# Local attention: the V projection in front of the next Q/K projection, probability transposes ahead of the scores

**Profiler page.** One profiled execution on the slowest core, in us unless ns is written; L12 is line 12 of the kernel. 1 busy time (PEld: TensorE's weight loads), 2 busy tenths in 40 slices (PEclk: granted clock), 3 DMA queues, 4 the chain that ended last, 5 costly groups with the idle time before them and its releaser, 6 DMA issues.

```text
span 955.4 us, 21625 instructions
## 1 busy us (share of the span) xinstructions
PE 867.7 (91%) x8575; PEld 702.2 (73%) x8575; DVE 707.0 (74%) x1082; ACT 609.7 (64%) x1342; POOL 552.2 (58%) x303
## 2 busy tenths in 40 slices
PE   5899999998999999999879987999999999789872
PEld 4787877776888888888666765888888888656551
DVE  5657566658999999999625559899999999335775
ACT  2243443444788888887757746888887888656550
POOL 3615455517777767776406567767776776126663
PEclk9799999999999999999989999999999999989996
DMA  7200100101212221211100001221222111100001
GB/s 244 59 1 23 34 24 1 23 1 34 46 36 46 46 47 35 47 36 36 35 1 17 7 1 45 47 46 35 46 46 47 36 36 36 24 1 1 22 23 44
DMA packets 28852, 33.77 MB, mean 35 GB/s; under 512 B 6312, under 2 KB 17490, under 8 KB 28498
## 3 DMA queue, kind: packets, MB, share of 16 engines
q1 hardware_dynamic: 26866, 29.91, 13.0%
q10 hardware_dynamic: 1888, 2.49, 0.8%
HBM read 9.05 MB, written 2.10 MB: 12 GB/s over the span
## 4 chain that ended last, share of the span: by engine, by line
PE 76%; DVE 11%; issue 4%; ACT 4%; POOL 3%; DMA 0%; POOLq 0%; ACTq 0%; DVEq 0%
PE ps L1346 7%; PE ps L1467 6%; PE ps L1433 6%; PE ps L1413 6%; PE ps L1370 5%; PE ps L1337 5%; PE ps L1339 4%; PE ps L1338 4%; PE ps L1397 3%; PE ps L1693 3%; PE ps L1689 3%; PE ps L1690 2%; PE ps L1364 2%; PE ps L824 2%; PE ps L1723 2%
## 5 line engine op out<-in xcount | busy, mean ns | idle before, releaser
L1173 POOL TENSOR_TENSOR qkr<-rc,rs 128x1024 f32<-128x1024 f32 x64 | 152.2, 2379 | 114.7 <-DVE qkn L1291 113.0
L1175 POOL TENSOR_TENSOR rn<-ss,mhalf 128x16 f32<-128x16 f32 x64 | 186.3, 2911 | 28.2 <-DVE ss L1313 27.2
L1200 ACT ACTIVATE prb<-ps,nmx 128x128 f32<-128x128 f32 x512 | 138.7, 390 | 1.0 <-DVE nmx L1262 0.9
L1192 ACT ACTIVATE pT<-ps 128x512 f32<-128x512 f32 x128 | 77.8, 608 | 68.9 <-PE ps L1346 68.9
L1277 DVE TENSOR_TENSOR rc<-ps,tcos 128x1024 f32<-128x1024 f32 x64 | 78.3, 1224 | 27.1 <-PE ps L1339 26.9
L1337 PE MATMUL ps<-wqkv_main,hT_rest 128*128 128x512 f32 x192 | 88.3, 460 | 4.1 <-ACT sq L1232 4.1
L1262 DVE TENSOR_REDUCE nmx<-ps 128x4 f32<-128x512 f32 x128 | 82.2, 684 | 11.7 <-PE ps L1370 11.7
L1291 DVE TENSOR_TENSOR qkn<-qkr,rn 128x1024 f32<-128x1024 f32 x64 | 85.7, 1338 | 5.9 <-POOL rn L1175 5.8
L1346 PE MATMUL ps<-ident,prb 128*128 128x128 f32 x512 | 84.6, 289 | 2.4 <-ACT oT L1214 1.4
L1467 PEld LDWEIGHTS ps<-VA,pT 128*64 128x64 f32 x1024 | 65.0, 138 | 23.2 <-issue 22.6
L1283 DVE TENSOR_TENSOR rs<-ps,tsin 128x512 f32<-128x512 f32 x128 | 81.8, 681 | 0.0
(11 more groups left out here) (199 smaller groups left out, 2249.4 us busy)
## 6 DMA issues: line engine op xcount, KB each, us to landing
VA<-VB SPq DMA_DIRECT2D x128, 130.0 KB, 2.3
hT<-XS SPq DMA_DIRECT2D x32, 128.0 KB, 2.3
out<-VB SPq DMA_DIRECT2D x8, 256.0 KB, 2.3
XS<-in_L_ffn_wqkv SPq DMA_DIRECT2D x2, 768.0 KB, 4.3
xin<-in_L_attn_x SPq DMA_DIRECT2D x3, 512.0 KB, 3.9
rel_q<-in_c_rel ACTq DMA_DIRECT2D x1, 1024.0 KB, 7.7
XS<-in_c_rot SPq DMA_DIRECT2D x1, 1024.0 KB
w<-in_L_ffn_w SPq DMA_DIRECT2D x1, 682.0 KB
```

The lines of the kernel that those rows point to most:

```text
L1173: nc.gpsimd.tensor_tensor(qkr[:], rc[:], rs[:], ALU.add).then_inc(add_r, 1)
L1175: nc.gpsimd.tensor_tensor(rn16[:, j % 2, :], ss16[:, j % 2, :], mhalf[:], ALU.pow).then_inc(rn_r, 1)
L1200: last = nc.scalar.activation(prb[:, j % 2, k, :], ps[:, BS + f, h * P:(h + 1) * P], ACT.Exp, bias=nmx[:, k:k + 1])
```

**Starting point.**

| | before |
|---|---|
| median time, 3 runs | 953.98 us (952.45 to 954.03) |
| profiled execution, its own time | 957.23 us |
| its span | 955.4 us |
| mean granted TensorE clock | 0.971 |
| busy: TensorE / VectorE / ScalarE / GpSimd | 91% / 74% / 64% / 58% |
| chain that ended last, TensorE's share | 76% |
| busy in 340 to 400 us: TensorE / VectorE / ScalarE / GpSimd | 60.0 / 55.3 / 49.1 / 42.0 of 60 us |

**Task.**

```python
h = shift_token(x)
q, k, v = split(h @ wqkv)              # to 8 heads of 64
q = l2norm(q) * qs;  k = l2norm(k) * ksc
q, k = rotary_xpos(q, k)
sim = einsum('bhwid,bhwjd->bhwij', bq * 8, look_around(bk))
attn = softmax(where(mask, -max, sim))
o = einsum('bhwij,bhwjd->bhwid', attn, look_around(bv))
x = x + o @ wo
```

**Patch.** On TensorE the second half of the probability transposes moves ahead of the scores, and the V projection moves from between these transposes and the value products to the end of the step, directly ahead of the next step's Q/K projection. On ScalarE the copy of V into `VB` moves from ahead of the exponentials to the start of the next step, ahead of the copy `oT`; it is for the same tile as before. No instruction is added or removed.

```diff
--- before.py
+++ after.py
@@ -1209,6 +1209,13 @@
                 j = t + 5
                 if j % TC == 0 and j < end:
                     shifted_main(b, j)
+                j = t + 2
+                if 0 <= j < end:
+                    act.wait_ge(v_mm, cnt(b, j, 1, 1))
+                    if due(cnt(b, j - 2, 2)):
+                        act.wait_ge(pv_mm, cnt(b, j - 2, 2))
+                    v = ps[:, BV, :].rearrange("p (h d) -> p h d", h=H)
+                    nc.scalar.activation(VB[:, j % 4, :, 0:DH], v, ACT.Copy).then_inc(v_r, 1)
                 if t >= 0:
                     act.wait_ge(ot_mm, cnt(b, t, 1, 1))
                     nc.scalar.activation(oT[:], ps[:, BP, :].rearrange("p (m n) -> p m n", n=P), ACT.Copy).then_inc(ot_r, 1)
@@ -1233,13 +1240,6 @@
                 j = t + 1
                 if 0 <= j < end:
                     keep_pT(b, j, 1)
-                j = t + 3
-                if 0 <= j < end:
-                    act.wait_ge(v_mm, cnt(b, j, 1, 1))
-                    if due(cnt(b, j - 2, 2)):
-                        act.wait_ge(pv_mm, cnt(b, j - 2, 2))
-                    v = ps[:, BV, :].rearrange("p (h d) -> p h d", h=H)
-                    nc.scalar.activation(VB[:, j % 4, :, 0:DH], v, ACT.Copy).then_inc(v_r, 1)
                 j = t + 2
                 if 0 <= j < end:
                     exps(b, j)
@@ -1433,24 +1433,14 @@
                         last = nc.tensor.matmul(ps[:, BV, 0:P], wo[:, l, m, :], oT[:, m, :],
                                                 start=(m == 0), stop=(m == INNER // P - 1))
                     last.then_inc(wo_mm, 1)
+                j = t + 1
+                if 0 <= j < end:
+                    transpose_probs(b, j, 1)
                 j = t + 2
                 if 0 <= j < end:
                     if t < 0:
                         scores_ready(b, j)
                     scores(b, j)
-                j = t + 1
-                if 0 <= j < end:
-                    transpose_probs(b, j, 1)
-                j = t + 3
-                if 0 <= j < end:
-                    if due(cnt(b, max(t + 1, 0))):
-                        pe.wait_ge(x1_r, cnt(b, max(t + 1, 0)))
-                    if due(cnt(b, j)):
-                        pe.wait_ge(v_r, cnt(b, j))
-                    if l == 0 and t == -3:
-                        pe.wait_ge(exp_r, FIRST + B * NT)
-                        pe.wait_ge(gs_r, FIRST + 4 * B)
-                    project(j, BV, 2).then_inc(v_mm, 1)
                 j = t + 1
                 if 0 <= j < end:
                     pe.wait_ge(v_r, cnt(b, j, 1, 1))
@@ -1468,6 +1458,16 @@
                                                         pT[:, 4 * f + h, w * W:(w + 1) * W], val[:, j % 4, 2 * h + f, :],
                                                         start=True, stop=True)
                         last.then_inc(pv_mm, 1)
+                j = t + 3
+                if 0 <= j < end:
+                    if due(cnt(b, max(t + 1, 0))):
+                        pe.wait_ge(x1_r, cnt(b, max(t + 1, 0)))
+                    if due(cnt(b, j)):
+                        pe.wait_ge(v_r, cnt(b, j))
+                    if l == 0 and t == -3:
+                        pe.wait_ge(exp_r, FIRST + B * NT)
+                        pe.wait_ge(gs_r, FIRST + 4 * B)
+                    project(j, BV, 2).then_inc(v_mm, 1)
 
             loops(pe, "pe", step)
```

**Outcome.** New time over old: 1.0285, so slower.

The changed kernel takes 983.23 us (median of 4 runs, 982.28 to 984.29) against 954.0 us before (median of 4 runs, 952.45 to 962.48). The medians lie 29 us apart; the ratio of the runs is 1.0285, interval 1.0248 to 1.0322, which is 27 us, and the spans of the two profiled executions, 982.3 and 955.4 us, differ by 27 us as well.

A forecast was written before the change was run, and what follows sets the result against it. The prediction took the loop from the transposes of `on` through scores, maxima and `on` as the bound: about 0.27 us for each of some 60 full steps, 16 us, on 954 us gives 970 us, range 959 to 981 us.

The forecast's parts named there:

- the hand-over: Between the end of `on` and its transposes on TensorE: semaphore and first weight load, taken as 0.06 to 0.2 us.
- TensorE's sum stays: TensorE, busy 60.0 of 60 us at 7.85 us a tile: no instruction is removed, so its total work is unchanged.
- The loop as what would set the step: Transposes of `on`, scores, maxima, sum of squares, `on`, transposes again: lengthened, 0.2 to 0.35 us later a tile; slower 0.87.
- The loop's slack: From the end of `on` (394.19) to its transposes (394.45): 0.26 us to spare, out of which semaphore and first weight load come.
- The size of the addition to the loop: Second half of the probability transposes, now ahead of the scores: the maxima start 0.41 us later.
- the bank that ScalarE must empty first: Probability transposes reuse a bank ScalarE empties at 389.30, which TensorE now wants at 389.37: up to 0.13 us more.
- Fill and drain: Outside the full steps: may return one or two microseconds.
- VectorE's idle 0.46 us ahead of the rotation: VectorE's wait before the rotation: cannot help, since it now turns up in front of the maxima.
- V's move as harmless: V projection on TensorE: its old place behind the scores and its new place both lie outside the loop.
- The strongest way to the other side: V beside Q/K shortens turns (about 0.1 us each), slack hides 0.41 us: 0.1 us less a step, 948 us; faster 0.07.

**Why the kernel became slower, and where the prediction was right or wrong.**

The main cause: a loop across two engines sets the step of the changed kernel. It runs from TensorE's transposes of the divided outputs `on` through the scores to VectorE's row maxima, sum of squares and division, and back to the transposes of `on`. Before the change TensorE's own work set the step at 7.85 us, and the loop had 0.20 us of slack beyond the 0.06 us that the hand-over takes. The second half of the probability transposes, put ahead of the scores, lengthened the loop by 0.69 us, so a plain step became 8.33 us. The 28 full steps of each layer took 25.7 us longer together, 0.46 us each (every fourth step was 7.97 us before and lost less), of the 27 us between the two profiled executions. When the 1.21 us reduction of squares was taken out of the loop on VectorE, with TensorE's and ScalarE's new order kept, the kernel took 958.94 us against 957.21 us and a plain step 7.92 us. That shows the loop to be the cause of nearly all of the loss.

Point by point:

- **That the change removes nothing and TensorE's sum stays** came out within 0.07 us a step, 7.85 us before and 7.92 us in the run with the reduction moved, but partly by luck: two changes inside the sum nearly cancel. The three groups of projection matmuls, now in a row, take 2.22 us instead of 2.38 us, and a new wait of 0.17 us stands behind the output projection.
- **The loop as what would set the step, and "slower"** was right. With the transposes moved and V left in place the kernel took 986.68 us against 956.39 us, with the same 4.82 us from the transposes of `on` to the maxima.
- **The loop's slack**, taken as 0.26 us less 0.06 to 0.2 us for the hand-over, was right at its larger end: `on` ends 0.06 us before its transposes start when they wait for it, which leaves 0.20 us.
- **The size of the addition to the loop is the step that failed, and in it the wait behind the output projection above all.** The prediction added 0.41 us, the spacing of the four transposes in their old place. It noted up to 0.13 us for the bank that ScalarE must empty first, and left that out of the sum. Measured were 0.69 us: about 0.46 us for the transposes themselves, 0.17 us that TensorE stands still behind the output projection, and 0.05 us more from the transposes of `on` to the next ones when TensorE restarts behind a wait. Against the 0.20 us of slack that makes 0.48 us in a plain step instead of the 0.27 us of the sum, and 983 us instead of 970 us, 2 us above the range. The hand-over, taken at 0.06 to 0.2 us, was on the other side: at 0.06 us it hid some 0.07 us of the miss. The run with half of the transposes ahead of the scores measured the part that comes with the first transpose: by the transposes' own time (about 0.2 us against 0.20 us of slack) it would have cost nothing, and it took 973.74 us against 957.21 us, with the maxima 0.47 us later, 0.24 us of them fixed.
- **Fill and drain** were to return one or two microseconds. With all else outside the full steps they added about 1 us.
- **VectorE's idle 0.46 us ahead of the rotation "cannot help"** was right as the order stood: it turned up as 1.19 us ahead of the maxima. It was usable all the same, for work of another tile: the reduction of squares fits there, and with it the changed kernel went from 983.23 us to 958.94 us.
- **V's move as harmless** holds in the full change only. Alone it costs 12.8 us (969.18 against 956.39 us): the value products then stand directly behind the transposes that feed them and wait for ScalarE's 0.60 us copy until it ends. In the full change the scores cover that copy.
- **The strongest way to the other side**, the slack hiding the transposes and fewer turns shortening TensorE's sum to 948 us, did not come about. The turns did get shorter, by 0.16 us a step (2.38 to 2.22 us), but the wait behind the output projection takes that back: even with the loop shortened, TensorE's step is 7.92 us, not 7.75.

That the 0.17 us behind the output projection are the wait for the bank is read from the trace and not shown by a run. The program has that wait there, and the transposes start 0.14 us after ScalarE has emptied the bank (386.21 + 0.62 = 386.83, 386.97) in every step read, but ScalarE's copy follows TensorE at a fixed distance in all of them, and no run gave the transposes another bank. The turn from full-array matmuls to the masks' 64x64 tiles is no part of the addition: it cost about 0.10 us behind the output projection before the change and costs the same behind the transposes now.

**What to carry to other kernels.**

Where one engine looks full, look for loops that go through a second engine and come back, and compare their length with the step: here 0.20 us of slack stood behind a TensorE that was busy for 60 of 60 us, and a pure reordering lost 3%. Price moved work by what it will wait for in its new place, above all the buffer that it writes, and add that to its own time: here 0.17 us of waiting came to 0.46 us of work, and decided the size of the loss. When an in-order queue idles in such a loop, move another tile's work into the idle stretch, and look first at what the other engines do in that stretch.

**What the runs showed of the hardware.**

- **A tiny VectorE instruction can wait out a long one of GpSimd.** A clamp of 128x16 values took 0.17 us while GpSimd was not adding, and 1.20 us when it began in the middle of GpSimd's 2.36 us sum, ending within 0.03 us of it. A reduction over 128x1024 in the same stretch kept its 1.21 us. Moving the clamp with the reduction made the changed kernel 1000.14 us, moving the reduction alone 958.94 us. The Trainium skill, "SBUF — State Buffer", section "Who interferes with whom", has both: a `tensor_scalar` may take the port pair shared with GpSimd, a `tensor_reduce` never does. In the changed kernel a product with two SBUF inputs took 2.23 us instead of 1.22 us when GpSimd's 1.28 us split of the input ran at its start.
- **Going from full-array matmuls to the 64x64 matmuls of the masks costs about 0.1 us.** Four transposes took 0.56 us from start to start ahead of the masks and 0.47 us ahead of the full-array output projection, and the weight loads stood still for 0.17 us before the masks, waiting for no other engine. The masks came 0.21 us behind the last output projection matmul before the change, where such matmuls start 0.11 us apart in a row. The Trainium skill, "TensorEngine Tiling (Array Packing)", section "Key Properties", says that changing the tiling mode drains TensorE; this agrees with it.
- **Busy time hid a wait.** With only the transposes moved, TensorE was busy 59.8 of 60 us although it stood still about 0.19 us a step, since the shown duration of a 512-column matmul (0.39 us) is longer than its spacing in a row (0.23 us).
